# Two 3x3 convolutions with group norms in a four-layer kernel: other engines, other grouping, another order of loads

### What does this kernel compute?

```python
# layer 0: h = quantise(clip(bn(gn(x)))); out = conv3x3(h, wq1 * pat1)          batch norm over all images
#          h = quantise(clip(bn(out)));   x = x + conv3x3(h, wq2 * pat2) + gn(x)  weights and activations of 4 bits
# layer 1: v = gn(x); pooled = mean(v[:, :64]); kern = 3x3 kernels per image and channel from a small MLP on pooled
#          x = x + concat(depthwise(mix(v[:, :64]), spatial_13x13 + kern), v[:, 64:])   mix: 1x1, 64 to 64 channels
# layer 2: attention within an image;  layer 3: 3x3 convolutions with g = g_pos - g_neg, quantised
```

### What does the change do?

In the first stage the 3x3 weights are loaded ahead of x, and x without waiting for statistics; the weights of layer 3 are loaded after the second convolution instead, and their difference and its maximum are taken by VectorE there. GpSimd quantises the 3x3 weights; ScalarE takes the statistics of 7 of 32 chunks of x. In both convolutions GpSimd does the clamp. In the second, the group statistics go four images at a time; ScalarE normalises all 128 partitions in one instruction per image into a ring of its own (the upper half with 1 added to its scale); the mix has a weight of 64x128, half of it zeros, so that two steps add up in one bank, upper and lower half, and are evicted at once.

```diff
 # first stage, SyncE: loads
-            for k in range(XQ):
-                if k == XQ // 4:
-                    sp.dma_start(wbuf[:, 0:TAPS, :], d["w1"]).then_inc(s["s_wld"], 16)
-                    sp.dma_start(wbuf[:, TAPS:2 * TAPS, :], d["w2"]).then_inc(s["s_wld"], 16)
-                sp.dma_start(X[:, k * XCH:(k + 1) * XCH, :], x_cb[:, k * XCH:(k + 1) * XCH, :]).then_inc(xld[k], 16)
-            sp.dma_start(raw[:, 0:GW], d["gpos"].rearrange("p a b -> p (a b)")).then_inc(s["s_gld"], 16)
-            sp.dma_start(raw[:, GW:2 * GW], d["gneg"]).then_inc(s["s_gld"], 16)
...
-            sp.wait_ge(s["s_gsub"], 1)
-            load_x(NB // XCH // XQ - 1)
+            sp.dma_start(wbuf[:, 0:TAPS, :], d["w1"]).then_inc(s["s_wld"], 16)
+            sp.dma_start(wbuf[:, TAPS:2 * TAPS, :], d["w2"]).then_inc(s["s_wld"], 16)
+            for c in range(NXC):
+                k = c % XQ
+                wait(sp, xld[k], 16 * (c // XQ))
+                sp.dma_start(X[:, c * XCH:(c + 1) * XCH, :], x_cb[:, c * XCH:(c + 1) * XCH, :]).then_inc(xld[k], 16)
+            for n in range(2):
+                sp.dma_start(mixw[:, n, n * PD:(n + 1) * PD], d["mixw"]).then_inc(s["s_mld"], 16)
...
 # first stage, GpSimd: quantising the weights (was on VectorE), the difference of the last stage's weights
+                pool.tensor_scalar(w, w, wred[:, 5 + 10 * n:6 + 10 * n], 0.5, ALU.mult, ALU.add).then_inc(s["s_wq"], 1)
+                pool.tensor_scalar(w, w, QA, MAGIC, ALU.mult, ALU.add).then_inc(s["s_wq"], 1)
+                pool.tensor_scalar(w, w, -MAGIC, 2.0, ALU.add, ALU.mult).then_inc(s["s_wq"], 1)
+                pool.tensor_copy(whi[:, n], wbuf[:, n * TAPS:(n + 1) * TAPS, :]).then_inc(s["s_whi"], 1)
...
-            pool.tensor_tensor(gdif, raw[:, 0:GW], raw[:, GW:2 * GW], ALU.subtract).then_inc(s["s_gsub"], 1)
-            pool.partition_all_reduce(wred[:, 11:12], wred[:, 10:11], P, RMAX).then_inc(s["s_gmaxall"], 1)
 # first stage, ScalarE: sums and squares of 7 of the 32 chunks of x (VectorE keeps 25)
+            for m, c in enumerate(ACT_CHUNKS):
...
+                    nc.scalar.activation(x1[:, 4 + b // 2, b % 2, :], X[:, n, :], ACT.Copy, scale=1.0 / PIX,
+                                         accum_out=st1[:, n, 1:2]).then_inc(s["s_xact"], 1)
...
+                    nc.scalar.activation(x1[:, 4 + b // 2, b % 2, :], X[:, n, :], ACT.Square, scale=-1.0, bias=st1[:, n, 1:2],
+                                         accum_out=st1[:, n, 2:3]).then_inc(s["s_xact"], 1)
 # first stage, VectorE
-            V.tensor_reduce(wred[:, 10:11], gdif, AX_X, ALU.max, apply_absolute_value=True).then_inc(s["s_gmax"], 1)
 # 1st convolution: clamp on GpSimd (rings of 4 instead of 2), 3 of 4 evictions on VectorE instead of 2 of 4
+                    pool.wait_ge(s["s_u1"], 2 * t + 2)
+                    wait(pool, s["s_conv1"], t - 3)
+                    pool.tensor_scalar(hbf[:, j], hu8[:, j], QA, 0.0, ALU.min, ALU.max).then_inc(s["s_h1"], 1)
...
-                    V.tensor_scalar(hbf[:, j % 2], hu8[:, j % 2], QA, None, ALU.min).then_inc(s["s_h1"], 1)
...
-                if live(q, NT) and j % 2 == 1:
+                if live(q, NT) and j != 2:
...
 # 2nd convolution, GpSimd: clamp, both images of the input, one power per four images
+                    pool.tensor_scalar(hbf[:, k], hu8[:, k], QA, 0.0, ALU.min, ALU.max).then_inc(s["s_h2"], 1)
...
-                    pool.tensor_scalar(xin[:, k, 0, :], xin[:, k, 0, :], ab1[:, k, 0], ab1[:, k, 1], ALU.mult, ALU.add).then_inc(s["s_xr"], 1)
...
-                    pool.tensor_tensor(ra[:, k, :], ve[:, k, :], neghalf[:, 0:TS_], ALU.pow).then_inc(s["s_pow"], 1)
...
-                        pool.tensor_scalar(x1[PD:P, (j - 3) % 8, b, :], x1[PD:P, (j - 3) % 8, b, :], ram[PD:P, k, b:b + 1], rb[PD:P, k, b:b + 1],
-                                           ALU.mult, ALU.add).then_inc(s["s_xp"], 1)
...
+                        pool.tensor_scalar(xin[:, k, b, :], xin[:, k, b, :], ab1[:, j // 4, 0, n:n + 1], ab1[:, j // 4, 1, n:n + 1],
+                                           ALU.mult, ALU.add).then_inc(s["s_xr"], 1)
+                if j % 2 and live(t - 5, NT):
...
+                    pool.tensor_tensor(gra[:], gve[:], neghalf[:, 0:BS_], ALU.pow).then_inc(s["s_pow"], 1)
 # 2nd convolution, ScalarE: normalisation on 128 partitions, one eviction of the mix per four images
-                    nc.scalar.activation(xin[:, j % 4, 1, :], xin[:, j % 4, 1, :], ACT.Identity,
-                                         bias=b0[:, bass.ds(t * TS_ + 1, 1)], scale=a0p[:, bass.ds(t * TS_ + 1, 1)]).then_inc(s["s_xa"], 1)
...
-                        nc.scalar.activation(g1[:, (j - 4) % 2, b, :], x1[0:PD, (j - 4) % 8, b, :], ACT.Identity,
-                                             bias=rb[0:PD, k, b:b + 1], scale=ra[0:PD, k, b:b + 1]).then_inc(s["s_g1"], 1)
...
-                    nc.scalar.activation(xms[:, (j - 5) % 2].rearrange("p a b -> p (a b)"), bank[0:PD, 4 + (j - 5) % 2, :],
-                                         ACT.Copy).then_inc(s["s_mixev"], 1)
+                        nc.scalar.activation(normed[:, r, b, :], x1[:, (j - 6) % 8, b, :], ACT.Identity,
+                                             bias=shift[:, bass.ds(q * TS_ + b, 1)],
+                                             scale=scale_[:, bass.ds(q * TS_ + b, 1)]).then_inc(s["s_g1"], 1)
...
+                if live(q, NT) and j % 2 == 0:
...
+                    nc.scalar.activation(xms[:, r].rearrange("p a b -> p (a b)"), bank[:, 4 + r, :], ACT.Copy).then_inc(s["s_mixev"], 1)
 # 2nd convolution, TensorE: mix with a 64x128 weight padded by zeros, two mixes into one bank; group matmul per four images
-                    nc.tensor.matmul(bank[0:PD, 4 + (j - 4) % 2, :].rearrange("p (a b) -> p a b", a=TS_), mixw[:], g1[:, (j - 4) % 2],
-                                     start=True, stop=True).then_inc(s["s_mix"], 1)
...
-                    nc.tensor.matmul(bank[:, 7, 0:2 * TS_], group[:], mv[:, (j - 1) % 4].rearrange("p a b -> p (a b)"),
+                    ins = nc.tensor.matmul(bank[:, 4 + r, :].rearrange("p (a b) -> p a b", a=TS_), mixw[:, odd, :], normed[0:PD, (j - 6) % 4],
+                                           start=not odd, stop=bool(odd))
...
+                if j % 2 == 0 and live(t - 2, NT):
...
+                    nc.tensor.matmul(bank[:, 7, 0:6 * BS_], group[:], st1[:, bass.ds(b * BS_, BS_), :].rearrange("p b n -> p (b n)"),
                                      start=True, stop=True).then_inc(s["s_grp"], 1)
 # 2nd convolution, VectorE: per image bn_stats, per four images 7 small instructions; the two bn_aggr and 10 small ones per two images go
-                        V.bn_stats(bst[:, k1, b, :], x1[:, (j - 1) % 8, b, :]).then_inc(s["s_stc"], 1)
+                        V.bn_stats(st1[:, bass.ds(q * TS_ + b, 1), :].rearrange("p a b -> p (a b)"), x1[:, (j - 1) % 8, b, :]).then_inc(s["s_stc"], 1)
...
 # SyncE, at the end of the 2nd convolution: the last stage's weights, straight to their place
+                    sp.dma_start(gx, d["gpos"].rearrange("p a b -> p (a b)")).then_inc(s["s_gld"], 16)
+                    sp.dma_start(gminus, d["gneg"]).then_inc(s["s_gld"], 16)
...
 # VectorE, after the 2nd convolution and ahead of the large kernel
+            dve.wait_ge(s["s_gld"], 2 * 16)
+            link(V.tensor_tensor(gx, gx, gminus, ALU.subtract))
+            V.tensor_reduce(wred[:, 10:11], gx, AX_X, ALU.max, apply_absolute_value=True).then_inc(s["s_gmax"], 1)
...
 # large kernel, GpSimd: a second operation in each multiplication by a constant
-                    pool.tensor_scalar(uw[:, :, m, :], g3[n][x], scale, None, ALU.mult).then_inc(s["s_gone"], 1)
+                    pool.tensor_scalar(uw[:, :, m, :], g3[n][x], scale, 1.0, ALU.mult, ALU.mult).then_inc(s["s_gone"], 1)
```

More of the change, by code:

```diff
@@ L28 @@
 XQ = 8
+NXC = NB // XCH
+ACT_CHUNKS = (1, 5, 9, 13, 17, 21, 25)
 CPG = 4
@@ L137, in build @@
         zcor = sb("zcor", [P, 2])
-        mixw = sb("mixw", [PD, PD])
+        mixw = sb("mixw", [PD, 2, P])
         w1t = sb("w1t", [PD, 16])
@@ L158, in build @@
         col = sb("col", [P, 16])
-        hu8 = sb("hu8", [P, 2, TS_, PIX], U8)
-        hbf = sb("hbf", [P, 2, TS_, PIX], BF16)
+        hu8 = sb("hu8", [P, 4, TS_, PIX], U8)
+        hbf = sb("hbf", [P, 4, TS_, PIX], BF16)
         xin = sb("xin", [P, 4, TS_, PIX])
         x1 = sb("x1", [P, 8, TS_, PIX])
[L163 to L172, removed]
+        xms = sb("xms", [P, 2, TS_, PIX])
+        gsums = sb("gsums", [P, BS_, 3])
+        gsq, gmsq, gve, gra = (sb(n, [P, BS_]) for n in ("gsq", "gmsq", "gve", "gra"))
         pooled = sb("pooled", [P, NB])
@@ L262, in build @@
         x1_st = [sem(f"s_x1st{k}") for k in range(8)]
+        xh_st = [sem(f"s_xhst{k}") for k in range(4)]
         xm_st = [sem(f"s_xmst{k}") for k in range(2)]
@@ L317, in step @@
                     sp.dma_start(xin[:, j % 4], x_cb[:, bass.ds(t * TS_, TS_), :]).then_inc(xin_ld[j % 4], 16)
```

(206 more changed lines are left out.)

179 lines of the change are left out of this document (61 added, 118 removed).

### Where does the old version spend its time?

How to read it: one execution, slowest core, us unless ns; L and a number is a source line. 1 busy time by engine, 2 the same in 40 slices (tenths; PEclk the granted TensorE clock), 3 DMA queues, 4 the chain that set the end, 5 groups by cost and what they waited for, 6 DMA issues and landing times.

```text
span 1731.2 us, 33841 instructions
## 1 busy us (share of the span) xinstructions
PE 1531.7 (88%) x9294; PEld 1108.2 (64%) x9294; DVE 1434.8 (83%) x3590; ACT 1162.2 (67%) x2442; POOL 582.9 (34%) x629
## 2 busy tenths in 40 slices
PE   0079799999799857999999999999999999999994
PEld 0023222222397744888888888888888888888883
DVE  7979876777399964789989989989989989989985
ACT  1079666667576636677777777777777777777763
POOL 3100365666344401223333332332332332333321
PEclk9999655656699988999999999999999999999997
DMA  7900255555746660021131131131131131131122
GB/s 269 301 1 0 63 160 146 164 161 168 249 119 179 176 110 25 26 62 38 36 73 36 36 73 36 36 73 36 36 73 36 36 73 36 36 73 36 37 49 37
DMA packets 112513, 147.60 MB, mean 85 GB/s; under 512 B 7745, under 2 KB 98369, under 8 KB 110930
## 3 DMA queue, kind: packets, MB, share of 16 engines
q1 hardware_dynamic: 87250, 121.86, 21.6%
q0 software_dynamic: 25216, 25.17, 10.5%
HBM read 78.13 MB, written 68.88 MB: 85 GB/s over the span
## 4 chain that ended last, share of the span: by engine, by line
PE 30%; DVE 23%; issue 15%; POOL 12%; ACT 5%; DMA 2%; POOLq 1%; DVEq 1%; ACTq 0%; SPq 0%
PE bank L1148 10%; POOL x L398 4%; PE bank L1214 4%; PE bank L1194 3%; POOL whi L980 3%; POOL ra L388 3%; ACT X L1021 3%; DVE X L912 3%; PE bank L800 2%; DVE X L1361 2%; PE bank L1163 2%; DVE X L1333 2%; DVE X L1345 2%; PE bank L1177 2%; PE bank L1173 2%
## 5 line engine op out<-in xcount | busy, mean ns | idle before, releaser
L1148 PE MATMUL bank<-X 128*128 128x240 f16 (+1 forms) x5184 | 619.0, 273 | 4.2 <-ACT X L1011 3.5
L1148 PEld LDWEIGHTS bank<-X 128*128 128x128 f16 x5184 | 508.7, 99 | 77.3 <-issue 3.7
L986 POOL TENSOR_TENSOR X<-X 128x512 f16<-128x512 f32 x96 | 139.8, 1471 | 304.9 <-ACT X L1011 304.9
L486 PE MATMUL bank<-hbf,whi 128*128 128x480 bf16 (+2 forms) x640 | 208.1, 462 | 28.8 <-DVE hbf L703 10.3
L1021 ACT ACTIVATE X<-bank,X 128x256 f32<-128x256 f32 x256 | 117.9, 472 | 93.0 <-DVE X L1273 93.0
L486 PEld LDWEIGHTS bank<-hbf,whi 128*128 128x128 bf16 x640 | 69.4, 122 | 130.7 <-issue 81.6
L1273 DVE TENSOR_REDUCE X<-bank 128x2 f32<-128x512 f32 x128 | 85.5, 685 | 60.6 <-PE bank L1194 60.6
L1214 PE MATMUL bank<-X 128*128 128x256 f32 x512 | 123.2, 384 | 0.9 <-ACT X L1037 0.9
L1029 ACT ACTIVATE X<-X 128x256 f32<-128x256 f32 x256 | 109.1, 505 | 19.5 <-DVE X L1280 19.5
L1194 PE MATMUL bank<-X 128*128 128x256 f32 x512 | 121.6, 380 | 0.3 <-DVE X L1236 0.3
L912 DVE SCALAR_TENSOR_TENSOR X<-X 128x225 f32<-128x225 f32 x256 | 113.3, 509 | 0.0
(11 more groups left out here) (217 smaller groups left out, 3175.2 us busy)
## 6 DMA issues: line engine op xcount, KB each, us to landing
X<-in_x SPq DMA_DIRECT2D x32, 512.0 KB, 6.2
xin<-in_x SPq DMA_DIRECT2D x64, 256.0 KB, 2.8
x_scratch<-x SPq DMA_DIRECT2D x64, 256.0 KB, 2.0
xin<-x_scratch SPq DMA_DIRECT2D x32, 512.0 KB, 5.0
out<-x SPq DMA_DIRECT2D x32, 512.0 KB, 4.3
out<-wbuf POOLq DMA_DIRECT2D x32, 512.0 KB, 6.2
X<-in_band SPq DMA_DIRECT2D x8, 1536.0 KB, 9.4
xm_scratch<-xms SPq DMA_DIRECT2D x64, 128.0 KB, 2.4
```

The costliest lines, as they stand in the source:

```text
L486: ins = nc.tensor.matmul(o[:, :, yo, xo], w[:, n, tap, :], r[:, :, yi, xi], start=opens, stop=closes and tap == which[-1], skip_group_chec ...
L986: pool.tensor_tensor(vlo[:, r, n].rearrange("p k e x -> p (k e x)"), vf[:, n].rearrange("p k e x -> p (k e x)"), vhi[:, r, n].rearrange("p ...
L1148: ins = nc.tensor.matmul(o[:, :, xo], w[:, 3 * g + tap, m, :], v[:, r, pair, :, e, xi], start=(part == 0 and tap == 1 and e == 0), stop=(p ...
```

### How long did it take before?

| | |
|---|---|
| time, median of 3 (lowest to highest) | 1724.25 us (1717.65 to 1729.39) |
| profiled execution: its time, its span | 1732.9 us, 1731.2 us |
| start of the first convolution, first clamp | 94.80 us |
| busy: PE, DVE, ACT, POOL | 88%, 83%, 67%, 34% |

### What was predicted before the run?

In the second convolution GpSimd's work with waits, 3.2 us, and TensorE's work, 4.25 us, were taken to bound the step. 1724 - 25 - 13 + 8 gave about 1694 us, between 1645 and 1722, chance 0.70 for faster.

### Faster or slower?

New time over old: 1.043, so slower.

The changed kernel takes 1789.93 us (median of 4, 1789.81 to 1791.48) against 1720.95 us (median of 4, 1709.96 to 1729.39): 1.043 times as long, interval 1.038 to 1.048. The prediction of 1694 us, faster, fell on the wrong side.

A forecast was written before the change was run, and what follows sets the result against it.

The forecast's parts named there:

- The second convolution: a step between 3.2 and 4.25 us, 25 us less in all: Second 3x3 convolution: GpSimd's 3.2 us and TensorE's 4.25 us enclose the step; 3.8 us expected, about 25 us less over 64 steps.
- some 0.6 us of waits: Second convolution, GpSimd's step: waits added to clamp 1.1, input 1.1 and half a power 0.4 us, making 3.2 us.
- That little of TensorE's work goes: Second convolution: the mix keeps 512 columns, the group matmul comes once in two steps; about 4.25 us at the low clock.
- from 4.2 us a step to 3.8: Second convolution: mean step of some 4.2 us before, 3.8 us expected with the clock up some 40% of the time.
- The first stage, 13 us less: First stage: x issued behind 3.5 MB of last-stage weights and a 3.73 us reduction leave the path, 13 us less.
- The passage to the large kernel, 8 us more: Before the large kernel: the moved work comes back as a load, a subtraction and the reduction, 8 us more.
- The first convolution, level: First convolution: with 1.3 us a step on GpSimd, its time stays level.
- The strongest way to the other side, a slow clamp on bytes of 1.7 us: GpSimd's clamp, slowed by VectorE: first convolution 38 us more, second gaining little, 1740 us in all; slower had chance 0.08.
- the 1.1 us of the forecast: Second convolution: GpSimd's clamp of 512 elements, scaled from 0.56 us for 256, about 1.1 us.

### Why was the prediction wrong?

The changed kernel takes 1789.9 us against 1721.0, and the main cause is a loop of waits in the second convolution, made by the order of instructions on four engines: one turn of 11.1 us for two steps, 5.55 us a step, of which TensorE works for some 4.4 us at its low clock (11.1 us less the 2.3 us that it waits for the squares, over two steps). From the first residual sum to the last the stage took 252.0 us before and 327.8 us after. That it is the loop is shown by three cuts at different links: with the power of the group norm put ahead of the clamp in GpSimd's step, one instruction moved, the kernel took 1692.5 us; with VectorE's coefficients put behind the squares, 1698.2 us; with the clamp back on VectorE, 1707.4 us (the last two measured once each). A second power per group, on an engine that idles more than half of the stage, added 31.5 us, nearly its whole 32 us. Of the 97.4 us that moving the power gave, some 54 are by estimate the loop against TensorE's pace of 4.35 us a step at the low clock; the rest, by the same estimate, came with a higher granted clock, 0.66 on average in the stage instead of 0.58.

- **The second convolution: a step between 3.2 and 4.25 us, 25 us less in all. Here the prediction failed.** The prediction took GpSimd's busy time with some 0.6 us of waits as the shortest step and TensorE's busy time as the longest. Both are bounds from below: an engine can't be faster than its work. So nothing held the step to 4.25 us, and it took 5.2 us on average. The order of the engines' queues was not followed. In the kernel before, the clamp stood on VectorE, and GpSimd's power waited only for VectorE and started some 0.1 us after its variance; now it starts 5.8 us after it. With the clamp on GpSimd, ahead of the power, the power waits for ScalarE's bytes, these for the eviction of the mix, the mix for taps and group matmul on TensorE, and the group matmul for squares that VectorE takes after the coefficients of the power before. What would have shown it is to write down, for each engine, what stands ahead of the power in its queue, and to add up durations around the circle.
- **That little of TensorE's work goes** was right, and the padded mix did not cost much: 2.07 us instead of 1.97.
- **The size without the loop** came close, in part by luck. With the power moved ahead the stage lasts 230.6 us, 21 us below the 252.0 of before (forecast: 25), but the forecast went from 4.2 us a step to 3.8, and the traces show 4.0 and 3.7: both levels were too high by about as much. The kernel takes 1692.5 us then, where 1694 was predicted. Against 1716.7 us for the kernel before, on the same chip, that is 24 us less (0.986 times, interval 0.981 to 0.990) where 30 was forecast, and in the traces 7.6 us come from the large kernel, which was not in the sum. The change is thus a gain of 1.4% with one instruction in another place, and a loss of 4.3% as it was made.
- **The first stage, 13 us less:** the direction was right and the size short; the first clamp starts at 76.0 us instead of 94.8, 18.8 us earlier.
- **The passage to the large kernel, 8 us more:** from the last residual sum to the first product 37.2 us instead of 30.2, so 7.0 us.
- **The first convolution, level:** the time from its first clamp to the first residual sum of the second is 98.2 us against 98.3.
- **The strongest way to the other side, a slow clamp on bytes of 1.7 us:** it did not happen. The clamp took 0.61 us; even the 1.1 us of the forecast, scaled by columns from a 256-column instruction on fp32, was too much. Its price of 1740 us is also not the sum of its terms: 1724 + 38 - 13 + 8 is 1757, and 1740 needs 17 us more from the second convolution, which was to gain little. The time ended on the other side by another way, which the prediction did not name.
- **Not in the sum:** the large kernel is 7.7 us shorter, 149.1 us from its first to its last product on VectorE instead of 156.8. Why is not shown; two multiplications on GpSimd that became shorter, below, are a candidate.

### What carries over to other kernels?

Before an instruction is moved to an idle engine, write down what it will stand behind and what will stand behind it there; if the thing behind it feeds, through other engines' queues, the thing it waits for in the next round, the queues form a loop, and its turn is the sum of all durations on it, with the handing over between them. Busy times bound a pipelined stage only from below. In this trace the loop was seen by no engine being fully busy, by waits of the same count on several engines, and by a ready result whose reader started microseconds later; putting that reader first in its engine's step took 97 us off, with no instruction changed.

### What did the runs show of the hardware?

Two of GpSimd's multiplications by a constant in the large kernel became 2.6 and 2.8 times as fast in the changed kernel, where each has a second operation, a multiplication by 1.0, in place of none. They work on the same 768 columns; the rows are in the columns used above, first before, then after:

```profile
L856 POOL TENSOR_SCALAR wbuf<-wbuf x3: 2127/2128/2132, 504.4 to 581.9; 128x768 f32<-128x768 f32 x3
L857 POOL TENSOR_SCALAR wbuf<-wbuf x3: 2407/2408/2410, 506.4 to 584.0; 128x768 f32<-128x768 f32 x3
```

```profile
L868 POOL TENSOR_SCALAR wbuf<-wbuf x3: 821/821/824, 568.2 to 637.0; 128x768 f32<-128x768 f32 x3
L869 POOL TENSOR_SCALAR wbuf<-wbuf x3: 852/857/857, 569.1 to 637.9; 128x768 f32<-128x768 f32 x3
```

In the same stage the longest of VectorE's 256 products fell from 4.5 to 2.3 us. No run took the second operation alone, so that it is the cause is argued, not shown. Not every multiplication became faster: the one over 1152 columns took 3.6 to 3.9 us before, and in the changed kernel 1.22 us ahead of the large kernel's products on VectorE and 2.8 and 4.1 us among them. The Trainium skill, page "SBUF — State Buffer", section "SBUF: two separate sides", says that GpSimd and VectorE share a pair of ports that one of them holds for a whole instruction; the spread of one instruction from 1.22 to 4.1 us goes with that, and no run here isolates it.

TensorE's granted clock did not follow its busy time. The kernel before held 0.50, the 1.2 GHz level, over 40 us in which it was busy without a gap; with the power moved ahead it was busy for 34.91 of 40 us at a mean of 0.76, and in the changed kernel for 29.43 of 40 us at 0.54. What raises it in this mixture of taps and fp32 mixes was not tried.
